# Re-ordering the joins between the layers of a four-layer attention stack

### Which function is being tuned?

```python
x = layer0(x, ctx)          # one head of 256
x = layer1(x, ctx)          # 16 heads of 16, then an MLP of 1024
x = layer2(x, ctx)          # 32 query heads on 8 key heads, norm behind
# layer 3, 16 heads of 128, keys and values with one extra row (bias_k, bias_v)
x = x + cross_attention(layer_norm(x), ctx)   # q, k, v, softmax, wo
x = x + cross_attention(layer_norm(x), ctx)
x = x + gelu(layer_norm(x) @ w_fc1 + b_fc1) @ w_fc2 + b_fc2
```

### What was edited?

It re-orders steps and moves a few between engines; no product is added or left out. The first scores of layer 2 (EARLY_A) start two steps earlier in the MLP of layer 1 and take in a fourth score step and the first turn. The first keys of layer 3 move into the last blocks of layer 2's attention. The three joins of layer 3 are new lists, which also reach over more units; the moments of a norm (m3, m4) stand right behind the output product that they read. In the joins the keys are moved out of the banks by ScalarE in place of VectorE, and of the two turned blocks of a norm (h3) one is read by ScalarE alone. The split of the last MLP's weights (F3) is in eight pieces in place of four, and the last addition of each half starts its first part when that part's sum is done.

The diff, cut to its core ("..." for what is left out):

```diff
-EARLY_A = {7: [("S", 2, 0)], 8: [("S", 2, 1), ("X", 2, 0)], 9: [("S", 2, 2), ("X", 2, 1)]}
+EARLY_A = {5: [("S", 2, 0)], 6: [("S", 2, 1), ("X", 2, 0)], 7: [("S", 2, 2), ("X", 2, 1)], 8: [("X", 2, 2), ("T", 2, 0), ("S", 2, 3)]}
...
+SPLIT3_AT = {18 + n: n for n in range(8)}
...
+        if n == 3 and u in SPLIT3_AT:
+            put("F3", (0, SPLIT3_AT[u]))
...
 ATTEND2 = [step for step in quad_order(
-    2, {3: [("x2", 1, 0)], 4: [("x2", 1, 1)], 5: [("q2", 1, 0)], 6: [("q2", 1, 1)], 10: two("ctx2", 0), 11: [("o2", 0, 0)], 12: [("o2", 0, 1)]},
+    2, {3: [("x2", 1, 0)], 4: [("x2", 1, 1)], 5: [("q2", 1, 0)], 6: [("q2", 1, 1)], 10: two("ctx2", 0), 11: [("o2", 0, 0)], 12: [("o2", 0, 1)],
+        13: [("k3", 0, (0, 0))], 14: [("k3", 0, (1, 0))]},
     {4: [("bias", 1, 2)], 5: [("W3", 0, 1)], 7: [("W3", 0, 2)], 8: [("W3", 0, 0)], 9: [("row3", 0, 0)], 11: [("m3", 0, 0)], 12: [("m3", 0, 1), ("n3", 0, 0)],
-     13: two("g3", 0), 14: two("y3", 0), 15: norm4(0, 0), 16: [("k3", 0, (0, 0)), *scaled4(0, 0), ("k3", 0, (1, 0))],
-     17: [("h3", 0, (0, 0)), ("h3", 0, (0, 1)), ("v3", 0, 0), ("bias3", 0, 0), ("v3", 0, 1), ("q3", 0, (0, 0))]}) if step not in sum(EARLY_A.values(), [])]
-JOIN_1 = (two("ctx2", 1) + [("q3", 0, (1, 0)), ("o2", 1, 0), ("o2", 1, 1), ("S3", 0, (0, 0)), *two("m3", 1), ("n3", 1, 0), *two("g3", 1), ("S3", 0, (1, 0)), ("P3", 0, (0, 0)),
-          ("k3", 0, (0, 1)), ("T3", 0, (0, 0)), ("P3", 0, (1, 0)), *two("y3", 1), ("k3", 0, (1, 1)), ("PV3", 0, (0, 0)), *norm4(0, 1), ("W3", 1, 1),
-          ("S3", 0, (0, 1)), ("T3", 0, (1, 0)), ("P3", 0, (0, 1)), ("v3", 0, 2), ("PV3", 0, (1, 0)), ("S3", 0, (1, 1)), ("T3", 0, (0, 1)), *scaled4(0, 1),
-          ("P3", 0, (1, 1)), ("v3", 0, 3), ("W3", 1, 2), ("PV3", 0, (0, 1)), ("h3", 0, (1, 0)), ("k3", 1, (0, 0)), ("h3", 0, (1, 1)), ("bias3", 0, 1),
-          ("T3", 0, (1, 1)), ("k3", 1, (1, 0)), ("q3", 0, (0, 1)), ("PV3", 0, (1, 1)), ("q3", 0, (1, 1)), ("WO3", 0, 0)])
+     13: two("g3", 0), 14: two("y3", 0), 15: norm4(0, 0), 16: [*scaled4(0, 0), ("v3", 0, 0)],
+     17: [("h3", 0, (0, 0)), ("h3", 0, (0, 1)), ("bias3", 0, 0)]}) if step not in sum(EARLY_A.values(), [])]
+JOIN_1 = (two("ctx2", 1) + [("v3", 0, 1), ("o2", 1, 0), ("m3", 1, 0), ("o2", 1, 1), ("m3", 1, 1), ("n3", 1, 0), *two("g3", 1),
+          ("q3", 0, (0, 0)), ("q3", 0, (1, 0)), *two("y3", 1), ("S3", 0, (0, 0)), ("k3", 0, (0, 1)), ("m4", 0, (1, 0)), ("P3", 0, (0, 0)), ("m4", 0, (1, 1)),
+          ("n4", 0, 1), ("S3", 0, (1, 0)), ("k3", 0, (1, 1)), ("T3", 0, (0, 0)), ("W3", 1, 1), ("P3", 0, (1, 0)), ("S3", 0, (0, 1)), ("PV3", 0, (0, 0)),
+          ("T3", 0, (1, 0)), *scaled4(0, 1), ("v3", 0, 2), ("P3", 0, (0, 1)), ("h3", 0, (1, 0)), ("h3", 0, (1, 1)), ("S3", 0, (1, 1)), ("PV3", 0, (1, 0)),
+          ("v3", 0, 3), ("T3", 0, (0, 1)), ("P3", 0, (1, 1)), ("W3", 1, 2), ("k3", 1, (0, 0)), ("PV3", 0, (0, 1)), ("T3", 0, (1, 1)), ("WO3", 0, 0),
+          ("row3", 1, 0), ("k3", 1, (1, 0)), ("PV3", 0, (1, 1)), ("q3", 0, (0, 1)), ("v3", 1, 0), ("bias3", 0, 1), ("out3", 0, 0), ("S3", 0, (0, 2)),
+          ("P3", 0, (0, 2)), ("q3", 0, (1, 1)), ("W3", 1, 0), ("out3", 0, 1), ("S3", 0, (1, 2)), ("T3", 0, (0, 2)), ("P3", 0, (1, 2)), ("v3", 1, 1),
+          ("PV3", 0, (0, 2)), ("S3", 0, (0, 3)), ("T3", 0, (1, 2)), ("P3", 0, (0, 3)), ("q3", 1, (0, 0)), ("PV3", 0, (1, 2)), ("S3", 0, (1, 3)),
+          ("T3", 0, (0, 3)), ("P3", 0, (1, 3)), ("q3", 1, (1, 0)), ("PV3", 0, (0, 3))])
 JOIN_2 = [("S3", 7, (0, 2)), ("T3", 7, (1, 1)), ("P3", 7, (0, 2)), ("k3", 8, (0, 0)), ("PV3", 7, (1, 1)), ("k3", 8, (1, 0)), ("W3", 8, 0), ("row3", 8, 0),
...
-          ("S3", 7, (1, 2)), ("T3", 7, (0, 2)), ("P3", 7, (1, 2)), ("out3", 7, 0), ("PV3", 7, (0, 2)), ("out3", 7, 1), *norm4(1, 0),
-          ("S3", 7, (0, 3)), ("T3", 7, (1, 2)), ("P3", 7, (0, 3)), ("v3", 8, 0), ("PV3", 7, (1, 2)), ("v3", 8, 1),
...
+          ("S3", 7, (1, 2)), ("T3", 7, (0, 2)), ("P3", 7, (1, 2)), ("out3", 7, 0), ("m4", 1, (0, 0)), ("PV3", 7, (0, 2)), ("out3", 7, 1), ("m4", 1, (0, 1)),
+          ("S3", 7, (0, 3)), ("T3", 7, (1, 2)), ("P3", 7, (0, 3)), ("n4", 1, 0), ("v3", 8, 0), ("PV3", 7, (1, 2)), ("v3", 8, 1),
+          ("S3", 7, (1, 3)), ("T3", 7, (0, 3)), ("P3", 7, (1, 3)), *scaled4(1, 0), ("k3", 8, (0, 1)), ("PV3", 7, (0, 3)), ("h3", 1, (0, 0)), ("h3", 1, (0, 1)),
+          ("k3", 8, (1, 1)), ("T3", 7, (1, 3)), ("v3", 8, 2), ("PV3", 7, (1, 3)), ("bias3", 1, 0), ("v3", 8, 3), ("W3", 9, 1),
...
+          ("q3", 8, (0, 0)), ("out3", 7, 2), ("m4", 1, (1, 0)), ("q3", 8, (1, 0)), ("S3", 8, (0, 0)), ("P3", 8, (0, 0)), ("out3", 7, 3), ("m4", 1, (1, 1)),
+          ("n4", 1, 1), ("S3", 8, (1, 0)), ("S3", 8, (0, 1)), ("T3", 8, (0, 0)), ("k3", 9, (0, 0)), ("y4", 1, (1, 0)), ("P3", 8, (1, 0)), ("y4", 1, (1, 1)),
+          ("PV3", 8, (0, 0)), ("S3", 8, (1, 1)), ("k3", 9, (1, 0)), ("T3", 8, (1, 0)), ("P3", 8, (0, 1)), ("W3", 9, 2), ("h3", 1, (1, 0)), ("h3", 1, (1, 1)),
+          ("P3", 8, (1, 1)), ("row3", 9, 0), ("PV3", 8, (1, 0)), ("T3", 8, (0, 1)), ("WO3", 8, 0), ("PV3", 8, (0, 1)), ("T3", 8, (1, 1)), ("v3", 9, 0),
+          ("PV3", 8, (1, 1)), ("v3", 9, 1), ("q3", 8, (0, 1)), ("bias3", 1, 1), ("out3", 8, 0), ("S3", 8, (0, 2)), ("P3", 8, (0, 2)), ("q3", 8, (1, 1)),
...
+JOIN_3 = [("S3", 15, (0, 0)), ("T3", 14, (1, 3)), ("P3", 15, (0, 0)), ("k3", 15, (0, 1)), ("PV3", 14, (1, 3)), ("S3", 15, (1, 0)), ("P3", 15, (1, 0)),
+          ("out3", 14, 2), ("T3", 15, (0, 0)), ("S3", 15, (0, 1)), ("P3", 15, (0, 1)), ("out3", 14, 3), ("T3", 15, (1, 0)), ("PV3", 15, (0, 0)),
+          ("S3", 15, (1, 1)), ("P3", 15, (1, 1)), ("WO3", 15, 0), ("q3", 15, (0, 1)), ("T3", 15, (0, 1)), ("PV3", 15, (1, 0)), ("v3", 15, 2),
+          ("T3", 15, (1, 1)), ("PV3", 15, (0, 1)), ("PV3", 15, (1, 1)), ("S3", 15, (0, 2)), ("P3", 15, (0, 2)), ("v3", 15, 3), ("out3", 15, 0),
+          ("m4", 2, (0, 0)), ("out3", 15, 1), ("m4", 2, (0, 1)), ("n4", 2, 0), ("k3", 15, (1, 1)), ("S3", 15, (0, 3)), ("T3", 15, (0, 2)), ("P3", 15, (0, 3)),
+          ("q3", 15, (1, 1)), ("PV3", 15, (0, 2)), *scaled4(2, 0), ("S3", 15, (1, 2)), ("S3", 15, (1, 3)), ("T3", 15, (0, 3)), ("P3", 15, (1, 2)),
+          ("P3", 15, (1, 3)), ("h3", 2, (0, 0)), ("h3", 2, (0, 1)), ("PV3", 15, (0, 3)), ("T3", 15, (1, 2)), ("PV3", 15, (1, 2)), ("T3", 15, (1, 3)),
...
-            order += [("out3", 15, 2), ("out3", 15, 3), *norm4(2, 1)]
+            order += [("out3", 15, 2), ("m4", 2, (1, 0)), ("out3", 15, 3), ("m4", 2, (1, 1)), ("n4", 2, 1)]
...
+KEYS_ON_ACT = {step[1:] for step in ATTEND2 + JOIN_1 + JOIN_2 + JOIN_3 if step[0] == "k3"}
...
-T_READERS = {"c": "AV", "wo": "A", "cols": "V", "p0": "A", **{n: ONE_EACH for n in ("x", "z1", "ctx1", "z2", "x2", "ctx2")}, "h3": "AV"}
+T_READERS = {"c": "AV", "wo": "A", "cols": "V", "p0": "A", **{n: ONE_EACH for n in ("x", "z1", "ctx1", "z2", "x2", "ctx2")}, "h3": None}
...
-             "q3": "A", "k3": "V", "v3": "V", "out3": "V", "up4": "A"}
+             "q3": "A", "k3": None, "v3": "V", "out3": "V", "up4": "A"}
-    return [(step, readers[step[0]][step[2]] if isinstance(readers[step[0]], dict) else readers[step[0]])
+    return [(step, ("A" if step[1:] in KEYS_ON_ACT else "V") if step[0] == "k3" else ("A" if step[2][1] else "AV") if step[0] == "h3" else
+             "A" if step[:2] in (("x2", 1), ("ctx2", 1)) else
+             readers[step[0]][step[2]] if isinstance(readers[step[0]], dict) else readers[step[0]])
...
                         act.wait_ge(S["T_full"], n + 1)
+                        if kt:
+                            if H3_AT[step] >= KT:
+                                act.wait_ge(N["h_low"], H3_AT[step] - KT + 1)
+                            nc.scalar.activation(turned3[:, kt], Tb[n % 2][:, :], ACT.Identity, bias=col(LN3[h][1], kt), scale=col(LN3[h][0], kt))
...
+                    elif what == "k3" and step[1:] in KEYS_ON_ACT:
+                        n = A_AT[step]
+                        hh, j = i
+                        act.wait_ge(S["A_full"], n + 1)
+                        if h:
+                            act.wait_ge(N["S_full"], GROUP_AT[h - 1, (hh, 2 * j + 1)] + 1)
+                        nc.scalar.activation(kT3[:, hh, j * NB:(j + 1) * NB, 0:P], Ab[A_BANK[n]][:, :].rearrange("p (b t) -> p b t", b=NB), ACT.Identity,
+                                             bias=const(1, h, hh)).then_inc(S["A_act"], 1)
...
-                        done3[0] += 1
-                        dve.wait_ge(S["T_act"], read_by(T_FILLS, n + 1, "A"))
-                        nc.vector.tensor_scalar(turned3[:, kt], Tb[n % 2][:, :], col(LN3[h][0], kt), col(LN3[h][1], kt), ALU.mult, ALU.add
-                                                ).then_inc(N["low_ready"], 1)
-                        dve.wait_ge(N["low_ready"], done3[0])
-                        nc.vector.tensor_tensor(low, turned3[:, kt], high.bitcast(F32), ALU.subtract).then_inc(S["T_dve"], 1)
+                        if kt == 0:
+                            dve.wait_ge(S["T_act"], read_by(T_FILLS, n + 1, "A"))
```

(61 more changed lines are left out.)

### What did one profiled run look like?

How to read it: one execution, slowest core, us unless ns; L and a number is a source line. 1 busy time by engine, 2 the same in 40 slices (tenths; PEclk the granted TensorE clock), 3 DMA queues, 4 the chain that set the end, 5 groups by cost and what they waited for, 6 DMA issues and landing times.

```text
span 913.2 us, 18227 instructions
## 1 busy us (share of the span) xinstructions
PE 849.5 (93%) x6223; PEld 726.1 (80%) x6223; DVE 584.6 (64%) x1924; ACT 446.8 (49%) x1139; POOL 306.6 (34%) x376
## 2 busy tenths in 40 slices
PE   7999889989998869999999999879999999998798
PEld 5766668866665768999999999759999898998597
DVE  3767765657889585666566656765566666655564
ACT  3456652227778335454555455344555546454321
POOL 8166620226767141222122222242233223212210
PEclk9999999998999989999999999989999999999799
DMA  9400000010010001101210113201210120110001
GB/s 270 121 2 2 1 1 2 1 49 11 2 37 1 1 24 36 59 24 36 59 59 24 36 58 106 57 13 36 59 51 14 54 59 24 35 24 1 1 1 47
DMA packets 33576, 34.19 MB, mean 37 GB/s; under 512 B 3286, under 2 KB 32640, under 8 KB 33488
## 3 DMA queue, kind: packets, MB, share of 16 engines
q1 hardware_dynamic: 32144, 31.60, 11.4%
q0 software_dynamic: 1344, 1.44, 0.7%
HBM read 31.97 MB, written 1.05 MB: 36 GB/s over the span
## 4 chain that ended last, share of the span: by engine, by line
PE 65%; DVE 8%; POOL 4%; issue 3%; ACT 2%; DVEq 0%; ACTq 0%; POOLq 0%
PE bank L340 13%; PE bank L341 13%; PE bank L342 13%; PE bank L1501 6%; PE bank L1481 5%; PE bank L1487 3%; PE bank L1407 2%; DVE E L965 1%; PE bank L1397 1%; PE bank L1421 1%; POOL E L746 1%; PE bank L1530 1%; PE bank L1532 1%; PE bank L1531 1%; PE bank L1372 1%
## 5 line engine op out<-in xcount | busy, mean ns | idle before, releaser
L794 POOL TENSOR_TENSOR E<-E,rs 128x256 f32<-128x256 f32 x128 | 79.0, 617 | 352.5 <-DVE rs L1216 352.5
L902 ACT ACTIVATE E<-bank,nm 128x129 f32<-128x129 f32 x256 | 92.1, 366 | 87.5 <-DVE nm L1210 86.6
L746 POOL TENSOR_TENSOR E<-E,nm 128x512 f32<-128x512 f32 x96 | 98.2, 1048 | 68.1 <-DVE nm L965 67.9
L803 ACT ACTIVATE PT<-bank 128x256 f32<-128x256 f32 (+1 forms) x130 | 50.3, 387 | 123.7 <-PE bank L1487 122.2
L965 DVE CUSTOM_DVE_ANT_0 E<-bank,mask 128x128 f32<-128x128 f32 x384 | 84.1, 284 | 12.3 <-PE bank L1397 9.3
L1216 DVE RECIPROCAL rs<-sum 128x2 f32<-128x2 f32 x128 | 21.2, 166 | 110.2 <-ACT E L902 110.1
L1501 PE MATMUL bank<-PT,v 128*128 128x128 f32 x512 | 81.2, 282 | 4.2 <-DVE v L1202 1.9
L1501 PEld LDWEIGHTS bank<-PT,v 128*128 128x128 f32 x512 | 74.3, 196 | 11.9 <-ACT PT L803 4.8
L1481 PE MATMUL bank<-kT,qT 128*128 128x129 f32 x512 | 78.1, 275 | 1.6 <-ACT qT L893 1.6
L340 PE MATMUL bank<-wo,ctxT 128*128 128x256 f32 x256 | 76.9, 300 | 0.8 <-DVE ctxT L1220 0.8
L340 PE MATMUL bank<-w_v,cT 128*128 128x256 f32 x256 | 76.9, 301 | 0.5 <-DVE kT L1192 0.5
(11 more groups left out here) (275 smaller groups left out, 2343.1 us busy)
## 6 DMA issues: line engine op xcount, KB each, us to landing
wst_q<-in_L_xattn_wq_dram SPq DMA_DIRECT2D x16, 256.0 KB, 2.8
wst_k<-in_L_xattn_wk_dram SPq DMA_DIRECT2D x16, 256.0 KB, 3.6
wst_v<-in_L_xattn_wv_dram SPq DMA_DIRECT2D x16, 256.0 KB, 3.6
wo_st<-in_L_xattn_wo_dram SPq DMA_DIRECT2D x16, 256.0 KB, 4.2
v_row<-in_L_xattn_bv_dram SPq DMA_DIRECT2D x16, 128.0 KB, 3.5
bias_v_row<-in_L_xattn_bias_v_dram SPq DMA_DIRECT2D x16, 128.0 KB, 4.3
oz<-in_ctx_dram SPq DMA_DIRECT2D x2, 512.0 KB, 7.4
x_all<-in_x_dram SPq DMA_DIRECT2D x2, 512.0 KB, 10.8
```

Source lines behind the costliest of these rows:

```text
L746: nc.gpsimd.tensor_tensor(E[:, t % SLOTS], E[:, t % SLOTS], nm[:, t % SLOTS, :, None].broadcast_to([P, 4, P]), ALU.subtract).then_inc(S["s ...
L794: nc.gpsimd.tensor_tensor(e, e, rs3[:, G % EXPS, 0:nb, None].broadcast_to([P, nb, P]), ALU.mult).then_inc(N["P_ready"], 1)
L902: last = nc.scalar.activation(E3[:, G % EXPS, b, :], Sb[G % 2][:, b * T3:(b + 1) * T3], ACT.Exp, scale=SCALE3, bias=nm3[:, G % EXPS, b:b + ...
```

### What were the times without the change?

| what | before |
|---|---|
| median of 3 runs | 913.3 us (911.75 to 917.24) |
| the profiled execution's own time | 915.0 us |
| its span in the profile | 913.2 us |
| TensorE busy | 849.5 us (93%) |
| VectorE busy | 584.6 us (64%) |
| ScalarE busy | 446.8 us (49%) |
| GpSimd busy | 306.6 us (34%) |
| mean granted clock of TensorE | 0.976 |

### Faster or slower?

Change in run time: -2.8%.

The changed kernel takes 888.3 us (median of 4 runs, 885.9 to 893.7), the kernel before 913.8 us in the same comparison: a ratio of 0.972, 95% interval 0.969 to 0.975. That is 25 us less, against the 14 us forecast; the time lies inside the stated range, 1.3 us above its lower end.

What follows compares the result with a forecast made beforehand. The prediction took TensorE, busy 93% of the span, as the bound. Idling 8 us, clock 5 us and earlier scores with last addition 1 us sum to 14 us: 913.3 - 14 = 899 us, 8 times in 10 between 887 and 914.

Steps and rivals of the forecast that it cites:

- Idle time at the joins: In the five stretches shown at the joins, about 40% of TensorE's 20.6 us of idling would go: 8 us.
- The clock: In four join stretches clocked at 0.75 to 0.83, half of the roughly 10 us clock loss would go: 5 us.
- The earlier scores and the last addition: At layer 2's attention start and the last addition, earlier steps would give about 1 us.
- The mechanism named, the chain through VectorE and GpSimd: At the joins, scaled probabilities and the turned norm end TensorE's waits, one 3.8 us; the change shortens this chain.
- The risk named: Longer lists and new score waits for loaded ScalarE: near 914 us or 918; chances 0.27 within 1%, 0.09 slower.

### Why was the prediction right, and which term was too small?

The direction and the place were right. TensorE bounds the kernel (93% busy before, 95% after), and what was to be had lay in its waits and its lowered clock where one layer or attention passes into the next. Passes in between take 31.4 us in both kernels. The sum was too small: 14 us forecast, 25 us measured in the medians, which is only 1.3 us inside the range; 29.1 us lie between the two profiled spans.

**Idle time at the joins: 8 us forecast, 11.7 us found.** The prediction let 40% of the idling go. It gave no working for that share, and that it came out is luck; the base was too small. It was taken from five stretches of the trace that held 20.6 us of idling, while the three joins, cut by the work in them, held 29.3 us; 17.6 us are left.

**The clock: 5 us forecast, about 7.4 us found.** The prediction let half of the clock's loss go. From the middle of layer 1's MLP to the last product TensorE's busy time fell by 10.4 us for the same matmuls, and 2.9 us of that belong to the early scores. That the clock falls because TensorE waits was only supposed in the prediction; it is shown now: 97 turns of the identity matrix put into the waits of the kernel before, with nothing re-ordered, made it 4.4 us faster (908.8 us against 913.2), and the stretch behind the longest wait went from a granted clock of 0.50 to 1.00.

**The earlier scores and the last addition: 1 us forecast, 5.4 us found in the trace.** This is the term that was mis-sized most. With the early scores of layer 2 alone put back, the stretch around them took 4.7 us longer and the kernel 891.7 us in place of 888.3. The kernel before waited 1.86 us for maxima there and then ran 6.8 us at half clock; scores that start two steps earlier in the MLP take both away. The end of the kernel behind the last product, where the earlier last addition works, was 0.7 us shorter. The last two parts of the 29.1 us stood in no term: 3.1 us of idle time in the rest of layer 2's attention, and 1.4 us in a first stretch that the change does not touch and that had less half clock in this execution.

**The mechanism named, the chain through VectorE and GpSimd, was right, and it takes order and engines together.** The main cause of the gain is that TensorE waits less for VectorE and GpSimd, 18.8 us in place of 38.9; its idle time falls by 16.9 us in all, 11.7 of it at the joins, and with fewer waits it keeps its clock, which takes 12.2 us off its busy time (1.9 of it in the first stretch, which the change does not touch). The new order alone, with the old engines, took 900.5 us (12.7 us gained); the new engines alone, on the old order, 905.9 us (7.2 us); both 888.3 us, 5 us more than the two added. (The earlier last addition and the eight weight pieces stood in both.) The order alone removes the 3.8 us wait behind the norm steps; the engines alone do not. Of the engines' part most belongs, by the difference of two runs, to the turned blocks of the normed x (with the second halves of x2 and ctx2, which were not parted from them). In the kernel before, such a block holds a bank of TensorE until VectorE has made its low part; the change gives one of two blocks to ScalarE alone and lets go of the other one's bank earlier. With the keys alone put back on VectorE the kernel took 890.4 us, which is hardly a difference; the prediction named keys and turned blocks side by side.

**The risk named came in small part.** The prediction feared new waits for a ScalarE loaded with keys and turned blocks. ScalarE got 14 us more work (446.8 to 460.6 us), and TensorE's waits for it rose by 5.8 us (9.1 to 14.9). They stay short, 1.5 us at the longest in the joins, and weigh little against the 20.1 us less for VectorE and GpSimd.

That moments stand directly behind their product was not tried by itself; what it gives is part of the lists' share.

### What carries over to other kernels?

Price a wait of a busy TensorE at more than its length: add the slower matmuls behind it, where the granted clock drops in the rows that follow. The full clock alone need not shorten a stretch, though: with the waits of the kernel before filled, the second join gained 3.3 us, the first only 0.4. Cut the two traces by work done, not by round times, before sizing what a change can gain. When several engines read a bank, ask which one releases it last; moving one such read off the busy engine and letting go of the other bank sooner gained about 10 us here, by the difference of two runs, and moving the larger number of keys about 2.

### What did the hardware show?

The granted clock knows two levels in all these traces, 1.00 and 0.50 (2.4 and 1.2 GHz), and a value between them is a mean over a stretch. With the early scores as before, a wait of 1.86 us was followed by 6.8 us at the lower level with TensorE fully busy (40 matmuls in 6.81 us), and the stretch took 4.7 us longer than without it. The price varies: the same wait of 1.86 us was followed by 6.8 us at the lower level in the kernel before too, but by 3.4 us with the old orders on the new engines and by 3.4 us in the kernel with filled waits, which has no filling there.

The Trainium skill, "TensorE: Matmul & The Clock Gate", Part 1 (The HAM clock gate), says that the throttled state is the default and that activity releases the throttle; the filled waits agree, where turns of the identity kept the clock at 1.00 in the two places shown. Under its Terms it puts the penalty of throttled time at half of that time for the lower level. The traces give somewhat less: by the mean clocks of 0.976 and 0.992 about 44 us of the span before and 14 us of the span after were at the lower level, and for these 30 us busy time fell by 12.2 us, not by the 15 that this rule would estimate; the measurement decides. Part of the difference is that TensorE also stands idle at the lower level: of 13.7 us there in the third join before, it was busy for 9.6.

The clock also goes with the spread of equal programs: the changed kernel's four runs had mean clocks of 0.992, 0.990, 0.986 and 0.979, and took 885.9, 887.4, 889.3 and 893.7 us in that order.
